# A pause in the gathers of a recommendation tower, and a new order of its later stages

## What was changed

GpSimd waits, ahead of the first gather of tile 2, until the eight quarters of dot products of tiles 0 and 1 are done. The program order of TensorE, VectorE and ScalarE is changed with it: all eight quarters come first; then the later stages of tile 0 and of tile 1, then all transposes of tiles 2 and 3, then the dot products of tile 2; the later stages of tile 2 stand between the quarters of tile 3. VectorE's and ScalarE's lists of copies follow TensorE's order. No instruction of work is added or taken away. The diff, with the lists of GpSimd and TensorE whole and the other two engines' cut to the part of tiles 2 and 3:

```diff
@@ -156,6 +156,8 @@
             pool.wait_ge(ids_in, DMA)
             for t in range(tiles):
                 at = 0
+                if t == 2:
+                    pool.wait_ge(dots, 2 * QUARTERS)
                 for g, group in enumerate(GATHERED):
                     if t >= 2:
                         pool.wait_ge(turned, (t - 2) * GROUPS + g + 1)
@@ -301,43 +303,43 @@
             products(0, 1)
             products(0, 2)
             products(0, 3)
+            products(1, 0)
+            products(1, 1)
+            products(1, 2)
+            products(1, 3)
+            lay(0)
+            turn_z(0)
+            first_layer(0)
+            second_layer(0)
+            third_layer(0)
             turn(10)
-            lay(0)
-            products(1, 0)
-            turn_z(0)
-            products(1, 1)
-            first_layer(0)
-            products(1, 2)
-            second_layer(0)
-            products(1, 3)
-            third_layer(0)
+            lay(1)
+            turn_z(1)
             turn(11)
-            lay(1)
+            first_layer(1)
+            second_layer(1)
+            third_layer(1)
             turn(12)
-            turn_z(1)
             turn(13)
-            first_layer(1)
             turn(14)
-            second_layer(1)
+            turn(15)
+            turn(16)
+            turn(17)
+            turn(18)
+            turn(19)
             products(2, 0)
-            third_layer(1)
             products(2, 1)
             products(2, 2)
             products(2, 3)
-            turn(15)
+            products(3, 0)
             lay(2)
-            turn(16)
+            products(3, 1)
             turn_z(2)
+            products(3, 2)
             first_layer(2)
-            turn(17)
+            products(3, 3)
             second_layer(2)
-            turn(18)
             third_layer(2)
-            turn(19)
-            products(3, 0)
-            products(3, 1)
-            products(3, 2)
-            products(3, 3)
             lay(3)
             turn_z(3)
             first_layer(3)
@@ -436,35 +438,35 @@
...
+            keep_turned(16)
+            keep_turned(18)
             keep_products(2, 0)
-            keep_y(1)
             keep_products(2, 1)
             keep_products(2, 2)
             keep_products(2, 3)
+            keep_products(3, 0)
             keep_z(2)
-            keep_turned(16)
-            keep_h1(2)
-            keep_h2(2)
-            keep_turned(18)
-            keep_y(2)
-            keep_products(3, 0)
             keep_products(3, 1)
             keep_products(3, 2)
+            keep_h1(2)
             keep_products(3, 3)
+            keep_h2(2)
+            keep_y(2)
             keep_z(3)
             keep_h1(3)
             keep_h2(3)
@@ -526,31 +528,31 @@
...
+            keep_turned(15)
+            keep_turned(17)
+            keep_turned(19)
             keep_products(2, 0)
             keep_products(2, 1)
             keep_products(2, 2)
             keep_products(2, 3)
-            keep_turned(15)
-            keep_zt(2)
-            keep_h1(2)
-            keep_turned(17)
-            keep_h2(2)
-            keep_turned(19)
             keep_products(3, 0)
             keep_products(3, 1)
+            keep_zt(2)
             keep_products(3, 2)
+            keep_h1(2)
             keep_products(3, 3)
+            keep_h2(2)
             keep_zt(3)
             keep_h1(3)
             keep_h2(3)
```

More of the change, by code:

```diff
@@ L438, in _ @@
             keep_products(0, 3)
-            keep_turned(10)
-            keep_z(0)
             keep_products(1, 0)
             keep_products(1, 1)
+            keep_products(1, 2)
+            keep_products(1, 3)
+            keep_z(0)
             keep_h1(0)
-            keep_products(1, 2)
             keep_h2(0)
-            keep_products(1, 3)
             keep_y(0)
+            keep_turned(10)
             keep_z(1)
+            keep_h1(1)
+            keep_h2(1)
+            keep_y(1)
             keep_turned(12)
-            keep_h1(1)
             keep_turned(14)
-            keep_h2(1)
+            keep_turned(16)
+            keep_turned(18)
             keep_products(2, 0)
-            keep_y(1)
             keep_products(2, 1)
@@ L528, in _ @@
             keep_products(1, 0)
+            keep_products(1, 1)
+            keep_products(1, 2)
+            keep_products(1, 3)
             keep_zt(0)
-            keep_products(1, 1)
             keep_h1(0)
-            keep_products(1, 2)
             keep_h2(0)
-            keep_products(1, 3)
+            keep_zt(1)
             keep_turned(11)
-            keep_zt(1)
-            keep_turned(13)
             keep_h1(1)
             keep_h2(1)
+            keep_turned(13)
+            keep_turned(15)
+            keep_turned(17)
+            keep_turned(19)
             keep_products(2, 0)
```

## The computation

```python
e = jnp.stack([tbl_0[ids[:, 0]], ..., tbl_26[ids[:, 26]]], axis=1)   # 512 x 27 x 128
xactions = jnp.einsum('bfd,bgd->bfg', e, e)
z = xactions[:, _TRIL_I, _TRIL_J]                                    # 512 x 351
h = jnp.concatenate([z, dense_ctx], axis=1)                          # 512 x 367
h = jnp.maximum(h @ W_top1 + b_top1, 0.0)                            # 512
h = jnp.maximum(h @ W_top2 + b_top2, 0.0)                            # 256
y = h @ W_top3
```

## Baseline

| | |
|---|---|
| median of 3 runs | 137.1 us (136.67 to 137.75) |
| profiled execution | 136.74 us, span 134.9 us |
| TensorE busy | 115.2 us (85%) |
| GpSimd busy | 84.3 us (62%) |
| VectorE, ScalarE busy | 74.1 us, 54.7 us |
| chain that ended last | GpSimd 36%, TensorE 35%, VectorE 11%, issue 10% |

### Profiler output for the unedited kernel

One profiled execution on the slowest core, in us unless ns is written; L12 is line 12 of the kernel. 1 busy time (PEld: TensorE's weight loads), 2 busy tenths in 40 slices (PEclk: granted clock), 3 DMA queues, 4 the chain that ended last, 5 costly groups with the idle time before them and its releaser, 6 DMA issues.

```text
span 134.9 us, 2583 instructions
## 1 busy us (share of the span) xinstructions
PE 115.2 (85%) x1101; PEld 80.9 (60%) x1101; DVE 74.1 (55%) x88; ACT 54.7 (41%) x83; POOL 84.3 (62%) x79
## 2 busy tenths in 40 slices
PE   0828999999999999996897899899878996756992
PEld 0203455454554545542886799789866995655991
DVE  4399477979779797600287725425864013761011
ACT  3960050541514415144483735551891133761100
POOL 3788978888888988877778778777777800000000
PEclk9999999999999999999779999999997579998568
DMA  3999995211011110112121212212212200000000
GB/s 41 317 383 397 396 329 151 64 44 39 19 39 39 39 41 24 39 58 58 39 66 58 54 51 58 61 44 61 63 39 63 58 19 0 5 0 0 5 0 1
DMA packets 6496, 11.00 MB, mean 82 GB/s; under 512 B 3292, under 2 KB 3804, under 8 KB 6484
## 3 DMA queue, kind: packets, MB, share of 16 engines
q1 hardware_dynamic: 3108, 6.10, 13.0%
q0 software_dynamic: 2304, 4.72, 12.2%
q10 hardware_dynamic: 1072, 0.00, 0.4%
HBM read 10.82 MB, written 0.00 MB: 80 GB/s over the span
## 4 chain that ended last, share of the span: by engine, by line
POOL 36%; PE 35%; DVE 11%; issue 10%; DMA 3%; ACT 2%
POOL X L163 36%; PE ps_l L258 13%; DVE G L397 10%; PE ps_g L223 7%; PE ps_m L275 6%; PE ps_m L236 5%; PE ps_x L204 2%; DMA X<-in_tbl,ids_all 2%; ACT ZT L496 1%; DMA ids_all<-in_ids 1%; PE ps_l L287 1%; PE ps_m L246 1%; ACT G L491 1%; DVE h2T L417 1%; DVE Z L404 0%
## 5 line engine op out<-in xcount | busy, mean ns | idle before, releaser
L163 POOL DMA_INDIRECT X<-in_tbl,ids_all x72 | 83.4, 1159 | 23.1 <-issue 21.6
L188 PE MATMUL ps_l<-onehot,tbl 128*128 128x512 bf16 x72 | 28.0, 389 | 2.8 <-DVE onehot L383 2.8
L397 DVE COPY G<-ps_g 26x208 f32<-26x208 f32 x32 | 19.4, 606 | 16.4 <-PE ps_g L223 15.6
L188 PE MATMUL ps_l<-onehot,rest 128*128 128x512 bf16 x72 | 28.1, 390 | 0.0
L188 PE MATMUL ps_l<-onehot,third 128*128 128x512 bf16 x72 | 28.0, 389 | 0.0
L478 ACT COPY ET<-ps_l 128x512 f32<-128x512 f32 x9 | 9.6, 1071 | 38.0 <-PE ps_l L188 38.0
L491 ACT COPY G<-ps_g 26x208 f32<-26x208 f32 x32 | 19.5, 610 | 9.9 <-PE ps_g L223 9.3
L383 DVE TENSOR_TENSOR onehot<-ids_row,vocab 128x4096 bf16<-128x4096 f16 x9 | 20.6, 2284 | 0.0
L223 PE MATMUL ps_g<-ET 128*58 128x52 f32 x512 | 17.9, 229 | 2.4 <-issue 0.9
L223 PEld LDWEIGHTS ps_g<-ET 128*58 128x58 f32 x512 | 16.5, 144 | 3.8 <-DVE G L397 1.9
L258 PE MATMUL ps_l<-ZT,w 128*128 128x128 f32 (+1 forms) x96 | 16.9, 354 | 1.8 <-ACT ZT L496 1.8
(11 more groups left out here) (33 smaller groups left out, 61.8 us busy)
## 6 DMA issues: line engine op xcount, KB each, us to landing
tbl<-in_tbl_look SPq DMA_DIRECT2D x9, 512.0 KB, 8.5
X<-in_tbl,ids_all POOLq DMA_INDIRECT x72, 2.5
w<-in_W_top SPq DMA_DIRECT2D x2, 256.0 KB
w<-in_W_top SPq DMA_DIRECT2D x1, 512.0 KB, 16.4
w<-in_W_top SPq DMA_DIRECT2D x1, 222.0 KB
Z<-in_dense_ctx SPq DMA_DIRECT2D x4, 8.0 KB
ids_all<-in_ids SPq DMA_DIRECT2D x1, 54.0 KB, 1.9
ids_l<-in_ids_look SPq DMA_DIRECT2D x1, 18.0 KB
```

The lines of the kernel that those rows point to most:

```text
L163: pool.indirect_dma_start(out=X[:, t % 2, at, :], out_offset=None, in_=tables[f][:, :], in_offset=bass.IndirectOffsetOnAxis(ap=ids_all[:, ...
L188: last = pe.matmul(ps_l[f % 2][:, :], part, onehot[:, slot, c, :], start=(c == 0 and n == 0), stop=(c == CHUNKS - 1 and n == 2))
L397: dve.tensor_copy(*g_part(t, r, q)).then_inc(g_dve, 1)
```

## Timing with the edit

The edit cost 16.0% of the run time.

The changed kernel takes 158.45 us (median of 10 runs, 157.08 to 159.02) where the kernel before takes 137.43 us in the same comparison: a ratio of 1.160 (95% interval 1.154 to 1.166). It is 21 us slower by these medians. The profiled execution has a span of 156.3 us, 21.4 us more than before.

A forecast was written before the change was run, and what follows sets the result against it. The prediction took GpSimd's unbroken stream of gathers to bound the kernel, as tile 3's dot products need its last piece. It summed 137.1 + 8 (later start) + 12 (tile 2's work behind the last gather) to 157 us, range 152.5 to 161.

The forecast's parts named there:

- two terms of 8 and 12 us: 8 us for dot products behind the last gather starting later; 12 us for tile 2's dot products and later stages there.
- its sum for the end of the pause: GpSimd's wait for eight quarters, paced by copies at 1.28 us each: 66.6 + 6 x 1.28 + 1.06, about 75.5 us.
- the strongest way to no loss: 36 gathers, relieved of other engines' copies, go at 0.7 us instead of 1.25: 137 us; chances faster 0.01, within 1% 0.02.
- the prices that the prediction lists: Tail: four quarters 5.1 us, laying of pairs 1.77, first layer 2.94 or 5.49, second layer about 2; transposes unpriced.
- Moving tiles 0 and 1 ahead buys nothing: they finish inside the gathers anyway.: Dot products and later stages of tiles 0 and 1, beside the late gathers: moving them earlier gains no time.

## Review

### Why the prediction was right

The main cause: the pause moves the last gather's landing by 13 us, and the new order leaves two tiles, not one, to be finished behind that landing. It takes both to lose 21 us. With the pause alone taken out the kernel took 145.78 us; with tile 2's work alone put back ahead of the last gather, 146.26 us; with both parts in, 158.45 us against 137.43 before. The prediction named this mechanism, and its two terms of 8 and 12 us came out at 9.1 and 12.3 us.

- **The pause delays the last landing by its length.** Foreseen were 12.2 us (its sum for the end of the pause makes 75.3 us, not the 75.5 written); the last gather started 12.96 us later (119.98 against 107.02 us). The gathers couldn't catch up: each kept its 0.94 us and 0.30 us of issue. That answers the strongest way to no loss, that undisturbed gathers would run at 0.7 us each: they didn't shorten at all.
- **Before, the dot products behind the last gather began well after its landing, so their start moves by less than the landing.** Foreseen were 8 us; measured are 9.1 us, from 114.19 us (tile 3's, before) to 123.25 us (tile 2's, after). The slack was TensorE's own: in the kernel before it reached the last group's transposes only at 112.73 us and without a wait, though that group should have landed at about 109.5 us (107.02 + 2.43).

```profile
112.73 0.53 PE L204 MATMUL ps_x<-ident,X 128*128 128x128 f32 x3
114.19 1.92 PE L223 MATMUL ps_g<-ET 128*58 128x52 f32 x64 [0.93 <-issue]
...
120.52 1.76 PE L236 MATMUL ps_m<-ident,G 1*128 1x1 f32 x26 [1.45 <-DVE G L397]
```

  A kernel with nearly the old order and a pause of 7 us showed the same slack from the other side: it took 141.45 us, only 3.9 us more than without that pause.
- **Tile 2's dot products and later stages behind the last gather: about 12 us.** The way from the first dot product behind the last gather to the end took 33.0 us, before 20.7 us: 12.3 us. All of it stands ahead of the laying of tile 3's pairs, which begins 19.1 us after that dot product (123.25 to 142.37 us) where it began after 6.3 us (114.19 to 120.52 us); from there to the end both kernels took about 14 us. With tile 2's work put back ahead of the last gather, this way took 20.4 us. The place and the kind of the cost were foreseen, its size only in part: the prices that the prediction lists add up to 11.8 or 14.4 us, by the clock of the first layer, and the step from there to 12 was a judgment on overlap without a working. That it fits to 0.3 us is partly luck.
- **"Moving tiles 0 and 1 ahead buys nothing: they finish inside the gathers anyway."** This fits the changed kernel, in which TensorE waits at the end of this stretch (between 95 and 123 us five times for gathered data, 16.2 us in all). But the sentence lets one think the move is free, and that is wrong: with the pause taken out, tiles 2 and 3 in their old order and only this move kept, the kernel took 145.98 us, 8 us more than before. The move takes dot products from between the small stages, and TensorE then reaches tile 3 at 123.9 us instead of 114.2 us, with the last gather long landed. In the changed kernel this loss is hidden behind the later landing, so it changed nothing in the sum. That last step is read from TensorE's waits; no run had the pause and the new tail with the old order of tiles 0 and 1.
- **The clock** stood in the prediction only as the first layer's 2.94 or 5.49 us; behind the last landing the changed kernel took 2.94 us for tile 2's and 4.80 us for tile 3's. The mean granted clock fell to 0.63 in the stretch in which TensorE waited. With extra matmuls that kept it at 1.00 there the kernel took 156.48 us, and the way from the first dot product behind the landing to the end was 0.7 us shorter. So the clock in the waits isn't the main cause.

The three kernels that leave out part of the change all lie near 146 us, and for different reasons. Without the pause, the last data land at 110 us and 33 us of work follow. With the pause and tiles 2 and 3 in their old order, the landing is at 122 us and 20 us follow. With neither, the last data land at about 111 us, but TensorE itself arrives only at 122 us, and again 20 us follow. The costs therefore don't add up: each run shows the later of two arrivals, gathers or TensorE, plus what is left to do behind it.

How much of the 8 us of the early order of tiles 0 and 1 is a lower clock and how much is missing overlap was read from TensorE's busy and idle time (3.8 and 4.0 us more), not tried by a run of its own.

### What to carry to other kernels

A stream that one engine issues at a fixed pace doesn't make up a pause, as the gathers here didn't: what counts is when its last piece lands, whether the consumer is ready by then, and how much work is left behind it. Order the work so that all but the last tile is done when the last piece lands, and keep independent work between the small dependent stages, or the consumer itself comes late. When parts of a change are undone one at a time and each leads to the same time, don't take them for one cause: each run may end on another path.

### What the runs showed of the hardware

A gather's row on GpSimd is not the time until its data is there: the row has 0.94 us, and the first transpose that needs the last gather starts 2.44 us after that gather did (119.98 to 122.42 us). The Trainium skill says so in "Perfetto Trace Analysis", section "DMA Instruction — SWDGE (GPSIMD)": the profiled end is the end of descriptor generation, not of the data movement. This trace agrees in that the data is there only 1.5 us behind the end of the row (120.92 to 122.42 us); what fills the row itself no run here shows.

From 63 us on the gathers' pace didn't depend on what the other engines did: 0.94 us with TensorE mostly idle (95 to 122 us of the changed kernel) and with all engines at work (63 to 95 us of the kernel before). Earlier it was not so even: in the kernel before, 15 of the 36 gathers ahead of that stretch, all between 9 and 57 us, while the small tables were looked up, took 1.74 to 3.04 us. What slowed them no run here tried. The dot products of tiles 0 and 1 gained nothing while the gathers stood still: 14 copies took VectorE 9.18 us in the pause, 0.66 us each, where in the kernel before six took 3.83 us beside running gathers, 0.64 us each. The first two quarters of tile 0, behind a short wait of TensorE at about 65 us, varied between executions: 3.25 us in the changed kernel's profile, with the granted clock at 0.52, behind a wait of 1.86 us; 1.92 us in four other runs, two of them behind waits as long (1.86 and 1.90 us).
